# A one-core transformer block on Trainium2: a new written-out order of units on every engine, flat load tiles, remainders read from PSUM, and extra TensorE products in the first stage

## The diff under test

1. The loops over images in every engine's program give way to one written-out list of the same units in another order; images overlap more (`scores(2, 0)` to `scores(2, 9)` stand between the experts of image 0, for instance). The SP list issues the stack copies piece by piece.
2. TensorE gets `spin(n)`: n products of a constant bf16 tile of ones, 256 columns each, into the bank that `scores_t` uses later. 82 of them stand before and between the units of the first stage.
3. `w_in`, `w_out` and the image tiles are laid out so that each partition's bytes are contiguous in a load; `w_attn` comes in two loads, after both first images.
4. ACT no longer writes a full fp32 copy of q and k; DVE forms the remainder straight from the PSUM bank. The bank is released by the remainder.
5. POOL makes the low parts of the expert weights as soon as their high parts exist; `w_in`'s high parts come in four steps. `m_row` becomes two tiles. Explicit table loads of ACT stand elsewhere.

```diff
@@ gpsimd
             norm_factors(0)
             norm_factors(1)
-            pool.wait_ge(s_max, 1)
-            for e in range(4):
+            wo_low(0)
+            wi_low(0)
+            wo_low(1)
+            wo_low(2)
+            for e in range(1, 6):
                 wi_low(e)
...
@@ scalar, qk_out
-                if b >= 1:
-                    act.wait_ge(s_p2[i], b)
...
                 last.then_inc(s_p0, 1)
-                for m in range(2):
-                    last = act.activation(qk[:, 2 * i + m, :], half(ps_qk(b, i), m), ACT.Identity,
-                                          bias=bqk[:, 2 * i + m:2 * i + m + 1])
-                last.then_inc(s_qkf, 1)
@@ scalar, the part of the order around the images' change
-                if now:
-                    logits(t)
-                    load_table(ACT.Exp)
-                    logits_exp(t)
-                    load_table(ACT.Gelu_apprx_tanh)
...
+            gelu(0, 7)
+            logits(1)
+            logits_exp(1)
+            gelu(1, 0)
...
+            load_table(ACT.Exp)
+            logits_exp(2)
+            gelu(2, 0)
+            weigh(1, 7)
+            gelu(2, 1)
+            max_rows_out(3, 0)
+            weigh(2, 0)
+            gelu(2, 2)
+            load_table(ACT.Gelu_apprx_tanh)
+            gelu(2, 3)
+            for h in range(3):
+                exp(3, h)
...
+            gelu(3, 0)
+            logits_exp(3)
+            for e in range(1, 4):
+                gelu(3, e)
@@ vector, pieces
-                dve.wait_ge(s_qkf, 2 * b + i + 1)
-                if b >= 1:
-                    dve.wait_ge(s_p2[i], b)
-                dve.tensor_tensor(qk[:, two(i), :], qk[:, two(i), :], piece[b % 2][0][:, two(i), :],
-                                  ALU.subtract).then_inc(s_rem[i], 1)
+                for m in range(2):
+                    at_ = 2 * i + m
+                    ins = dve.scalar_tensor_tensor(out=qk[:, at_, :], in0=half(ps_qk(b, i), m), scalar=bqk[:, at_:at_ + 1],
+                                                   in1=piece[b % 2][0][:, at_, :], op0=ALU.add, op1=ALU.subtract)
+                ins.then_inc(s_rem[i], 1)
@@ vector, the order of image 0's end
-            attn_out(0, None)
+            attn_out(0)
+            third_norm(0)
+            first_norm(2)
             x2T_low(0)
+            second_moments(2)
             logits_max(0)
+            second_norm(2)
             gates(0)
-            first_norm(2)
+            top_two(0)
             gates_transposed(0)
-            second_norm(2)
+            zn_split(2)
             first_acc(0)
@@ tensor
+            def spin(n):
+
+                for _ in range(n):
+                    pe.matmul(ps_t[0][:, 0:N], ones_b[:, 0:P], ones_b[:], start=True, stop=True)
+
+            pe.wait_ge(s_spin, 1)
+            spin(24)
             tok(0)
+            spin(12)
             tok(1)
             zn_transposes(0)
+            spin(20)
             qk_product(0, 0)
             qk_product(0, 1)
+            zn_transposes(1)
             v_product(0)
-            zn_transposes(1)
+            spin(4)
             qk_product(1, 0)
             qk_product(1, 1)
-            for h in range(4):
+            spin(4)
+            spin(2)
+            v_product(1)
+            spin(6)
+            for h in range(3):
                 scores(0, h)
-            v_product(1)
-            for h in range(4, 10):
+            spin(2)
+            scores(0, 3)
+            spin(2)
+            for h in range(4, 7):
                 scores(0, h)
+            spin(2)
...
             gate_transposes(0)
+            layer1(0, 2)
             b_out_product(0)
-            zn_transposes(2)
-            pv(1, 3)
-
+            o_transposes(1)
             qk_product(2, 0)
             layer2(0, 0)
...
+            layer1(0, 6)
+            x2_transposes(1)
+            scores(2, 0)
+            scores(2, 1)
+            layer2(0, 4)
+            scores(2, 2)
+            scores(2, 3)
+            layer1(0, 7)
```

More of the change, by code:

```diff
@@ L274, in load_x, with stack @@
                     sp.wait_ge(s_tok, b - 1)
-                sp.dma_start(xs[b % 2][:], xT[:, :, b * N:(b + 1) * N]).then_inc(d_x[b], 16)
-            def stack(b):
+                sp.dma_start(xs[b % 2][:], xT[:, b, :, :]).then_inc(d_x[b], 16)
+            def stack(b, i, pc):
+                st, table = ((q_st[b % 2], Q_PIECE), (k_st[b % 2], K_PIECE))[i]
                 if b >= 2:
                     sp.wait_ge(s_ST, H * (b - 1))
[L281 to L289, removed]
+                if pc == 0:
+                    sp.wait_ge(s_p0, 2 * b + i + 1)
+                else:
+                    sp.wait_ge((s_p1, s_p2)[pc - 1][i], b + 1)
+                for s in range(SLOTS):
+                    if table[s] == pc:
+                        sp.dma_start(slot(st, s), piece[b % 2][pc][:, two(i), :]).then_inc(d_stack[b], 16)
@@ L298, in _ @@
             load_x(1)
-            sp.dma_start(wi_raw[:], w_in).then_inc(d_wi, 16)
-            sp.dma_start(wo_raw[:], w_out).then_inc(d_wo, 16)
+            load_wa(0)
+            load_wa(1)
+            load_w_in()
+            load_w_out()
+            stack(0, 0, 0)
+            stack(0, 0, 2)
+            stack(0, 0, 1)
+            stack(0, 1, 1)
+            stack(0, 1, 2)
+            stack(1, 0, 0)
+            stack(1, 0, 2)
+            stack(1, 0, 1)
             load_x(2)
             load_x(3)
-            stack(0)
@@ L304, in _ @@
-            stack(1)
+            stack(1, 1, 2)
+            stack(1, 1, 1)
             max_rows(0, 0)
             max_rows(0, 1)
[L307 to L316, removed]
+            max_rows(1, 0)
@@ new lines, in _ @@
+            max_rows(1, 1)
+            stack(2, 0, 1)
+            stack(2, 0, 0)
+            stack(2, 0, 2)
+            stack(2, 1, 1)
+            stack(2, 1, 0)
+            stack(2, 1, 2)
+            max_rows(2, 0)
+            max_rows(2, 1)
+            stack(3, 0, 2)
+            store(0)
+            stack(3, 0, 0)
+            for e in range(3):
+                stack(3, 1, e)
+            stack(3, 0, 1)
+            store(1)
+            max_rows(3, 0)
+            max_rows(3, 1)
@@ L317, in _ @@
+            store(2)
+            store_last(0)
+            store_last(1)
             sp.wait_ge(d_out, 16 * (B - 1 + NT))
@@ L415, in _ @@
-            for e in range(1, 4):
-                wo_low(e)
+            residual(1)
+            wi_low(6)
+            wo_low(3)
+            wi_low(7)
             rsqrt(0)
-            residual(1)
+            norm_factors(2)
+            g_low(0, 0)
+            g_low(0, 1)
             wo_low(4)
+            for e in range(2, 5):
+                g_low(0, e)
             wo_low(5)
-            norm_factors(2)
+            rsqrt(1)
+            g_low(0, 5)
             wo_low(6)
             wo_low(7)
-            for e in range(4):
-                g_low(0, e)
@@ L426, in _ @@
-            rsqrt(1)
-            g_low(0, 4)
+            g_low(0, 6)
+            g_low(0, 7)
             residual(2)
[L429 to L439, removed]
-                    if now:
[L441 to L459, removed]
+            g_low(1, 0)
@@ new lines, in _ @@
+            add_weighted(0, 7)
+            g_low(1, 1)
+            g_low(1, 2)
+            norm_factors(3)
+            add_weighted(1, 0)
+            g_low(1, 3)
+            add_weighted(1, 1)
+            residual(3)
+            for e in range(4, 7):
+                g_low(1, e)
+            rsqrt(2)
+            g_low(1, 7)
+            g_low(2, 0)
+            add_weighted(1, 7)
+            g_low(2, 1)
+            add_weighted(2, 0)
+            g_low(2, 2)
+            g_low(2, 3)
@@ L461, in _ @@
+            add_weighted(2, 1)
+            g_low(2, 4)
+            g_low(2, 5)
+            rsqrt(3)
+            g_low(2, 6)
+            g_low(2, 7)
+            for e in range(7):
+                g_low(3, e)
         @block.scalar
@@ L634, in _ @@
             exp(1, 6)
-            exp(1, 7)
+            wo_high(3)
+            for h in range(7, 10):
+                exp(1, h)
             x2T_high(0)
-            exp(1, 8)
+            for h in range(10, 14):
+                exp(1, h)
             logits(0)
-            exp(1, 9)
+            exp(1, 14)
+            exp(1, 15)
             logits_exp(0)
-            for h in range(10, H):
-                exp(1, h)
             load_table(ACT.Gelu_apprx_tanh)
@@ new lines, in _ @@
+            logits_exp(1)
+            gelu(1, 0)
+            weigh(0, 7)
+            gelu(1, 1)
+            gelu(1, 2)
+            weigh(1, 0)
+            max_rows_out(2, 0)
+            gelu(1, 3)
+            load_table(ACT.Exp)
+            for h in range(4):
+                exp(2, h)
+            max_rows_out(2, 1)
+            exp(2, 4)
+            exp(2, 5)
+            znT_out(3)
+            exp(2, 6)
+            exp(2, 7)
+            weigh(1, 1)
+            for h in range(8, 12):
```

(269 more changed lines are left out.)

495 lines of the change are left out of this document (191 added, 304 removed).

## What the kernel has to compute

```python
h = patchify(x) @ W                       # 320 -> 256
h = (h - mean) * rsqrt(var + eps) * gamma
a = layernorm(h)
zn = layernorm(a) * ln_w + ln_b
q, k, v = split(zn @ W_qkv + b_qkv)       # 16 heads of 16
att = softmax(q @ k.T * 0.25) @ v
h = h + a + att @ W_proj + b_proj
x2 = layernorm(h)
p = softmax(x2 @ router_w); top 2 of 8 experts
h = h + sum_e p_e * (gelu(x2 @ w_in[e] + b_in[e]) @ w_out[e] + b_out[e])
```

## Baseline

| | us |
|---|---|
| time, median of 3 runs | 269.54 (267.48 to 269.86) |
| profiled execution, its own time | 268.65 |
| its span in the profile | 266.7 |
| PE busy | 215.8 (81%) |
| DVE busy | 151.6 (57%) |
| ACT busy | 141.6 (53%) |
| POOL busy | 100.4 (38%) |

### Its profile

One profiled execution on the slowest core, in us unless ns is written; L12 is line 12 of the kernel. 1 busy time (PEld: TensorE's weight loads), 2 busy tenths in 40 slices (PEclk: granted clock), 3 DMA queues, 4 the chain that ended last, 5 costly groups with the idle time before them and its releaser, 6 DMA issues.

```text
span 266.7 us, 4547 instructions
## 1 busy us (share of the span) xinstructions
PE 215.8 (81%) x1672; PEld 176.9 (66%) x1672; DVE 151.6 (57%) x382; ACT 141.6 (53%) x279; POOL 100.4 (38%) x94
## 2 busy tenths in 40 slices
PE   0846376798689659999799988997899699789995
PEld 0636364254467438999678856796777458789995
DVE  0086826976662852785559772496697203736324
ACT  1203457077534735637551967952837777267451
POOL 8321006675219071158334535033264101413350
PEclk9995977779999956999999999999999999979999
DMA  6995827000000000420001000430010000001001
GB/s 189 371 428 130 211 76 189 2 2 4 2 2 2 0 0 19 141 83 0 0 4 39 2 4 0 139 101 0 2 41 4 2 2 0 0 2 39 0 2 41
DMA packets 10653, 15.18 MB, mean 57 GB/s; under 512 B 1040, under 2 KB 9880, under 8 KB 10376
## 3 DMA queue, kind: packets, MB, share of 16 engines
q1 hardware_dynamic: 9336, 13.28, 16.0%
q10 hardware_dynamic: 1296, 1.61, 2.3%
HBM read 7.45 MB, written 1.05 MB: 32 GB/s over the span
## 4 chain that ended last, share of the span: by engine, by line
PE 57%; DVE 17%; issue 10%; ACT 8%; DMA 3%; POOL 3%; ACTq 0%; POOLq 0%; DVEq 0%
PE bank L1064 23%; PE bank L1292 9%; PE bank L1298 5%; PE bank L1138 4%; DVE neg_max L815 4%; PE bank L1081 4%; PE bank L1184 4%; PE bank L1168 4%; DMA xs<-xT_dram 3%; ACT probs L541 2%; DVE zn L731 1%; PE bank L1253 1%; DVE stats L723 1%; POOL factors L334 1%; PE bank L1197 1%
## 5 line engine op out<-in xcount | busy, mean ns | idle before, releaser
L366 POOL TENSOR_TENSOR g_lo<-stage_o,g_hi 128x512 fp32r<-128x512 f32 x31 | 39.8, 1284 | 87.5 <-ACT g_hi L587 64.8
L815 DVE TENSOR_REDUCE neg_max<-bank 128x2 f32<-128x512 f32 x64 | 41.4, 685 | 14.0 <-PE bank L1138 13.5
L541 ACT ACTIVATE probs<-bank 128x512 f32<-128x512 f32 x64 | 35.3, 595 | 18.8 <-PE bank L1168 18.7
L1064 PE MATMUL bank<-x2T_hi,wi_hi 128*128 128x256 f32 x128 | 37.4, 292 | 0.6 <-ACT stage_o L581 0.6
L581 ACT ACTIVATE stage_o<-bank,cols 128x256 f32<-128x256 f32 x64 | 26.7, 471 | 18.7 <-PE bank L1064 18.6
L845 DVE SCALAR_TENSOR_TENSOR stage_o<-bank,gate,stage_o 128x256 f32<-128x256 f32 x50 | 21.8, 477 | 24.9 <-PE bank L1298 24.9
L1064 PE MATMUL bank<-x2T_hi,wi_lo 128*128 128x256 f32 x128 | 35.7, 279 | 0.0
L1064 PE MATMUL bank<-x2T_lo,wi_hi 128*128 128x256 f32 x128 | 35.7, 279 | 0.0
L1138 PE MATMUL bank<-k_st,q_st 96*128 96x256 bf16 x128 | 24.7, 298 | 7.1 <-DVE neg_max L815 6.7
L1292 PE MATMUL bank<-wo_hi,g_hi 128*128 128x256 f32 x128 | 27.3, 295 | 2.1 <-DVE stage_o L845 2.1
L1168 PE MATMUL bank<-q_st,k_st 99*128 99x256 bf16 x128 | 23.9, 288 | 3.9 <-ACT probs L541 2.6
(11 more groups left out here) (124 smaller groups left out, 423.1 us busy)
## 6 DMA issues: line engine op xcount, KB each, us to landing
q_st<-piece SPq DMA_DIRECT2D x24, 128.0 KB, 2.4
k_st<-piece SPq DMA_DIRECT2D x18, 128.0 KB, 2.4
wi_raw<-w_in_dram SPq DMA_DIRECT2D x1, 2048.0 KB, 14.6
wo_raw<-w_out_dram SPq DMA_DIRECT2D x1, 2048.0 KB, 19.4
xs<-xT_dram SPq DMA_DIRECT2D x4, 336.0 KB, 10.2
wa_raw<-w_attn_dram SPq DMA_DIRECT2D x1, 1032.0 KB, 10.0
k_st<-piece ACTq DMA_DIRECT2D x6, 128.0 KB, 3.3
out_dram<-stage_o SPq DMA_DIRECT2D x3, 256.0 KB, 2.2
```

What stands on the lines that cost most here:

```text
L366: pool.tensor_tensor(g_lo[e % 2][:], g[e % 2][:], g_hi[e % 2][:].bitcast(F32), ALU.subtract).then_inc(s_glo, 1)
L541: act.activation(probs[:, h % (2 * G), :, :], both(ps_t[h % 2]), ACT.Exp, scale=SCALE).then_inc(s_exp, 1)
L815: dve.tensor_reduce(neg_max[:, :, h], both(ps_s[h % 2]), AX, ALU.max, negate=True).then_inc(s_max, 1)
L1064: mm = pe.matmul(o, w, x, start=(i == 0), stop=(i == len(pairs) - 1))
```

## Expected

Up to about 43 us a chain of small steps between engines bounds the kernel, after 105 us mostly TensorE. Savings of 6.0 + 0.4 + 4 + 4.5 = 15 us give 254.5 us, range 245 to 264.

## Timing with the edit

Faster: a run takes 11.8% less time than it did.

The changed kernel takes 237.34 us (median of 10 runs, 236.07 to 238.55) against 269.7 us for the kernel before in the same comparison. The ratio is 0.8816, 95% interval 0.8783 to 0.8848: 32 us, more than twice the 15 us forecast and outside the range of 245 to 264. A ratio leaves out executions over 1.5% above the fastest of their kernel; medians are over all of them.

The account below looks back on a forecast made before the run.

Parts of the forecast that it names:

- The middle: After 105 us, over the 160 us that remain: tighter mixture of scores and experts saves 4.5 us, the least certain term.
- The handover: Between images, 95 to 105 us: image 2's first norm ahead of image 0's gates and more ready layer-1 work save 4 us.
- The constant products: Up to about 43 us: they bring TensorE to the first patch, query and key products at full clock, saving 6.0 us.
- The lighter ScalarE and flat loads: First stage: dropping the fp32 copy of q and k saves 0.4 us net; flat loads are priced at nothing.
- The way to the other side: In-order queues: a unit written too early stalls all behind it; 274 us if real products are delayed too; over 1% slower 0.06.

## Looking back

### Why the prediction was wrong

**The cause.** The order of units is the gain. With every other part of the change in place and the old order kept, the kernel took 266.2 us; the changed kernel takes 237.3 us: 29 of 32 us. By the ends of the two intervals it is at least 26 us. The order does not save work (PE busy 215.8 us before, 214.1 after, weight loads 176.9 and 176.4); it keeps something ready for TensorE while the serial chain of an image (third norm, router, table load, gates) runs on the other engines. From 80 to 120 us the changed kernel has TensorE busy for all of the 40 us at full clock, where the kernel before had it busy for 14.3 of 20 us from 90 to 110, with a mean clock of 0.74.

**The middle, 4.5 us forecast, 17.4 measured.** This is the step that failed: the term for all that comes after image 1's router. The forecast said that after 105 us TensorE is busy over 85% of the time and mostly bounds the kernel, so little was left. The share was right (145.8 of 162.0 us, 90%) and the conclusion was not: the idle time that the profile itself shows in that stretch is 16.2 us, over three times the term. From the copy that feeds image 1's router to the end, 145.8 us before and 128.4 after, TensorE's idle time fell from 15.8 to 6.5 us, which is 9.3 of the 17.4. About 4 us more are 33 matmuls (1074 against 1041) that the new order has issued before that moment. The remaining 4 us or so were hidden in the busy time. A matmul of the experts is drawn as 280 to 290 ns long, but in a full row the next one starts 118 ns after it (24 in 2.83 us); so a wait of up to some 170 ns between two units is drawn as busy. Taking for each matmul the time to the next start, less the lower quartile of that time for its line and shape, an estimate from the two traces, about 34 us were lost before and about 21 after: 13 us fewer, as 9.3 and 4 make. With the old order TensorE is "busy" for 223.1 us and with the new one for 214.1, with nearly the same matmuls; part of this is the clock, on average 0.95 with the old order and 0.98 with the new. The Trainium skill, Perfetto Trace Analysis, section "Identifying the Most-Contended Engine", calls matmul busy share a poor measure of the distance to the limit, since matmuls are pipelined, and takes the share of peak arithmetic and the weight loads' share instead. This trace agrees: weight loads were busy 66% before and 76% after, a reading that would have left more room.

**The handover, 4 us forecast, 6.8 measured** between the copies that feed the routers of images 0 and 1. The place was right, and the norm chain of image 2 was on the chain there. That moving this norm ahead of the gates is what pays is not shown: with that move alone in the old order the profile gained 1.7 us by image 1's router and nothing at the end, but its ten runs spread from 259.6 to 268.7 us, and the two shortest are some 5 us under the old order. In the changed kernel TensorE has other images' matmuls through the whole of the stall.

**The constant products, 6.0 us forecast, about 3 measured** (2.6 us lost when they were taken out of the changed kernel; when they were put alone into the one before, it took 265.0 us, which is 2.7 us less by the ratio and 4.7 by the medians). The patch product did fall from 5.16 to 3.01 us. The query and key products were mis-sized: their slowness was counted in full, but once they are quicker VectorE's norms and then its row maxima, one every 0.6 us, end the waits. Without the constant products TensorE ran at the lower clock from 40 to 57 us, under those maxima, and it cost about 1 us: from the first row maximum to the copy that feeds image 0's router the kernel took 42.1 us, and kernels with the same lists and the products 41.0 and 41.4. The Trainium skill, TensorE: Matmul & The Clock Gate, "What's actually happening", has the lower clock as the default which activity releases; the early matmuls, twelve in 5.16 us against 2.59 us in the middle of the kernel, agree.

**The lighter ScalarE and flat loads, 0.4 us forecast:** nothing that can be told from zero (265.0 us with the constant products alone, 266.2 us with all parts in the old order). The reason given for the loads, that the chain waits only for the first image, does not exclude them, since that image is one of the flat loads; the first patch product starts at 6.5 us with them and at 7.0 without.

**The order in the first stage, put at nothing.** The forecast had no term for it. With all parts in the old order the copy that feeds image 0's router starts at 79.1 us, with the new order up to there at 75.0 and 75.1 us in two kernels: 4 us.

**The way to the other side.** The changed kernel has 15 table loads of 1.28 us on ScalarE instead of 12, and a few stand on the chain of waits, but ScalarE's busy time is lower than before, 139.5 against 141.6 us. The forecast's danger, a unit written too early that stalls an in-order engine, was not met in the changed kernel. Ten scores of image 2 and eight of image 3 put among the experts of the old order gave 269.4 us instead of 266.2, with intervals that overlap: they brought nothing, and that they cost 3 us is not shown.

**The gain is not a sum of moves.** Taking the early scores of images 2 and 3 from among the experts of the image two before costs the new order 11 us (248.5 against 237.3), putting them there gains the old one nothing. The new order up to image 1's router, with the old one behind it, took 264.9 us; the new order behind it alone 253.1; both 237.3; neither 266.2. The part up to the router spends the independent matmuls sooner and so finishes 9 us sooner; if nothing is at hand to take their place, TensorE stands nearly still from 113 to 120 us while the gates are made, and then runs at the lower clock. What stays open: which placements behind image 1's router, besides the early scores, carry the 13 us that they gain even on the old start; how much of the handover the norm's place is worth; and how much of the 29 us is clock and how much filled waits. From 95 to 105 us the clock was at 0.50 and 0.53 before, in the changed kernel it is at 1.00 from 80 to 120 us, and no run parts the two; behind image 1's router it was 0.99 before and 1.00 after, so there it can be little of it.

### What to carry to other kernels

Read TensorE's room from start-to-start times and from the weight loads' share, not from its busy share: here 90% busy stood beside nearly a quarter of the time lost. And set even the idle share against the term: 10% of 162 us was 16 us, where 4.5 were forecast. Find the serial chain of a stage (here norm, router, gates) and ask which independent matmuls are still unspent when it runs; here a part that spent them earlier gained only where others took their place, so orders have to be judged as a whole and measured as a whole. The Trainium skill, Perfetto Trace Analysis, "Optimization Strategy", says that interleaving regimes with different limits may help; the runs here agree for the whole order (29 us), while one piece of it alone brought nothing.

### What the runs showed of the hardware that was not expected

The granted clock of a profile can read 1.00 where the matmuls run at half pace: before, the column says 1.00 for the first 10 us and for 12 to 15 us, while twelve patch matmuls take 5.16 us from 7.8 us on, twice the 2.59 us of later ones. The column has its first record at 12.5 us. For the start of a kernel the spacing of matmuls is the surer sign.

Small VectorE operations between two SBUF tiles were held up while GpSimd worked. In the changed kernel a subtraction of 16 elements per partition took 0.18 us with GpSimd idle, and 1.13 us while GpSimd subtracted 128x512 tiles; a cast of the same size took 0.16 and 1.19 us. Row maxima, which read PSUM, kept their time (four in 2.48 us). That GpSimd is the cause is read from the times, which end with its operations; no run took its work away. VectorE with GpSimd idle, VectorE and then GpSimd at work, after:

```profile
38.73 0.18 DVE L904 TENSOR_TENSOR m_rem<-neg_max,m_piece 128x16 f32<-128x16 f32 x1
```

```profile
44.02 0.17 DVE L900 CAST m_piece<-neg_max 128x16 bf16<-128x16 f32 x1
44.23 1.13 DVE L904 TENSOR_TENSOR m_rem<-neg_max,m_piece 128x16 f32<-128x16 f32 x1
45.39 1.19 DVE L906 CAST m_piece<-m_rem 128x16 bf16<-128x16 f32 x1
46.61 0.18 DVE L908 TENSOR_TENSOR m_piece<-m_rem,m_piece 128x16 bf16<-128x16 f32 x1
```

```profile
42.83 3.72 POOL L433 TENSOR_TENSOR wi_lo<-wi_raw,wi_hi 128x512 fp32r<-128x512 f32 x3
```

The Trainium skill, GPSIMD Engine Reference, "Specifications", says that the two engines share their SBUF interfaces, with contention for VectorE instructions in a 2-port mode or with two SBUF inputs. The trace agrees for the subtraction at 44.23 us, which has two SBUF inputs. The cast at 45.39 us has one and took 1.19 us, that at 44.02 us kept its 0.17 us, near the border between two of GpSimd's operations; no run here shows in which mode either ran.
